# Graph attention kernel, two layers: layer 1's scores as one run of matmuls behind all four G products and a k projection

## What was changed

In the 30 equal steps TensorE's order becomes G chunk 0, 1, 2, 3, k projection of chunk 2, then the scores of all four chunks of G, then q projection of chunk 2. G's chunks 2 and 3 are copied into `k_sb[0]` and `q_sb[0]`, the buffers of layer 0's even chunks, once layer 0's scores of chunk 0 have read them; ScalarE's next copies into these (`k_out(t, 2)`, `q_out(t, 2)`) wait for the last of layer 1's scores. The waits move along with the products. The last step keeps its order and buffers.

```diff
--- before.py
+++ after.py
@@ -204,6 +204,10 @@
 
         def g_bank(c, stage):
             return bank[((2, 3, 0, 1), (0, 1, 4, 5), (6, 7, 3, 2))[stage][c]]
+
+        def g_land(c, stage):
+
+            return (g_sb[0], g_sb[1], k_sb[0], q_sb[0])[c] if stage == STEPS else g_sb[c % 2]
 
         def sa_bank(stage):
             return bank[(4, 3, 0)[stage]]
@@ -544,7 +548,7 @@
                 pe.wait_ge(s["act_g"], nth("act_g", u, c))
                 for g in range(GG):
                     cols_g = slice(g * P, (g + 1) * P)
-                    mm = nc.tensor.matmul(sa_bank(stage)[:, cols_g], g_sb[c % 2][:, cols_g],
+                    mm = nc.tensor.matmul(sa_bank(stage)[:, cols_g], g_land(c, stage)[:, cols_g],
                                           x1_land(u)[:, c, cols_g], start=(c == 0 and g == 0),
                                           stop=(c == C - 1), skip_group_check=True)
                 mm.then_inc(s["pe_sa"], 1)
@@ -762,18 +766,16 @@
                 pe.wait_ge(s["dve_x1"], nth("dve_x1", u, 3))
                 g_whole(u, 0, STEPS)
                 g_whole(u, 1, STEPS)
-                pe.wait_ge(s["dve_max"], nth("dve_max", t, 0))
-                pair_scores(u, 0)
                 pe.wait_ge(s["act_v"], nth("act_v", t, 2))
                 g_whole(u, 2, STEPS)
-                pair_scores(u, 1)
                 pe.wait_ge(s["act_v"], nth("act_v", t, 3))
                 g_whole(u, 3, STEPS)
-                pair_scores(u, 2)
-                pair_scores(u, 3)
+                pe.wait_ge(s["act_g"], nth("act_g", u, 0))
                 project_k(t, 2)
+                pe.wait_ge(s["dve_max"], nth("dve_max", t, 0))
+                for c in range(C):
+                    pair_scores(u, c)
                 project_q(t, 2)
-                pe.wait_ge(s["act_g"], nth("act_g", u, 2))
                 project_k(t, 3)
                 pe.wait_ge(s["act_g"], nth("act_g", u, 3))
                 project_q(t, 3)
@@ -895,7 +897,9 @@
                 act.wait_ge(s["pe_g"], nth("pe_g", u, c))
                 if stage == LAST and c >= 2:
                     act.wait_ge(s["pe_sa"], nth("pe_sa", u, c - 2))
-                nc.scalar.activation(g_sb[c % 2][:, :], g_bank(c, stage)[:, :], ACT.Identity,
+                elif stage == STEPS and c >= 2:
+                    act.wait_ge(s["pe_s"], nth("pe_s", u + 1, 1))
+                nc.scalar.activation(g_land(c, stage)[:, :], g_bank(c, stage)[:, :], ACT.Identity,
                                      bias=u1_c[:, c:c + 1]).then_inc(s["act_g"], 1)
 
             def exp1(u):
@@ -1058,6 +1062,7 @@
                 exps(t, 1, 1)
                 g_out(u, 2)
                 g_out(u, 3)
+                act.wait_ge(s["pe_sa"], nth("pe_sa", u, C - 1))
                 k_out(t, 2)
                 q_out(t, 2)
                 k_out(t, 3)
```

## The program it belongs to

```python
# layer 0: 8 heads of 64
Q, K, V = x @ W_q + b_q, x @ W_k + b_k, x @ W_v + b_v
scores = einsum('bihd,bjhd->bhij', Q, K) / sqrt(64)
scores += a[:, :, None] + c[:, None, :] + b_g + log(adjacency + EPS)
x = einsum('bhij,bjhd->bihd', softmax(scores), V) + x
# layer 1: one head of 512
q, k = x @ Wq + bq, x @ Wk + bk
scores = where(adj == 0, -1e18, einsum('bod,bid->boi', q, k) / sqrt(512))
attn = where(adj == 0, 0, softmax(scores))
x = x + einsum('boi,bie->boe', attn, x) @ Wc
out = layernorm(x) * gamma + beta
```

## Baseline

| | |
|---|---|
| median of three runs | 2262.97 us |
| the profiled execution: its own time | 2261.41 us |
| its span in the trace | 2259.6 us |
| TensorE matmuls busy | 2242.9 us (99%) |
| TensorE weight loads busy | 1867.9 us (83%) |
| VectorE busy | 1795.5 us (79%) |
| ScalarE busy | 1223.5 us (54%) |
| GpSimd busy | 987.3 us (44%) |
| mean granted TensorE clock | 0.998 |
| chain that ended last, TensorE's share | 95% |

### Profiler output for the unedited kernel

How to read it: one execution, slowest core, us unless ns; L and a number is a source line. 1 busy time by engine, 2 the same in 40 slices (tenths; PEclk the granted TensorE clock), 3 DMA queues, 4 the chain that set the end, 5 groups by cost and what they waited for, 6 DMA issues and landing times.

```text
span 2259.6 us, 39345 instructions
## 1 busy us (share of the span) xinstructions
PE 2242.9 (99%) x13258; PEld 1867.9 (83%) x13258; DVE 1795.5 (79%) x5363; ACT 1223.5 (54%) x3489; POOL 987.3 (44%) x1139
## 2 busy tenths in 40 slices
PE   9999999999999999999999999999999999999998
PEld 6788888888888888888888888888888888888886
DVE  6678878878788788887787887878878878878775
ACT  5555555655455555556554555555555545555553
POOL 0244354553445543545534455435454344554343
PEclk9999999999999999999999999999999999999999
DMA  7343333433333333334333433333333334333321
GB/s 244 112 131 108 127 117 126 131 108 128 118 131 125 122 117 127 117 126 131 108 127 111 137 127 124 115 120 124 126 122 116 128 110 138 126 121 119 117 94 57
DMA packets 189658, 277.46 MB, mean 123 GB/s; under 512 B 24592, under 2 KB 126096, under 8 KB 185232
## 3 DMA queue, kind: packets, MB, share of 16 engines
q1 hardware_dynamic: 189168, 274.42, 36.7%
q10 hardware_dynamic: 288, 0.52, 0.1%
HBM read 166.28 MB, written 108.59 MB: 122 GB/s over the span
## 4 chain that ended last, share of the span: by engine, by line
PE 95%; DMA 2%; DVE 2%; SPq 1%; ACT 0%; issue 0%; POOL 0%; DVEq 0%; POOLq 0%
PE bank L252 27%; PE bank L254 26%; PE bank L253 26%; PE bank L505 5%; PE bank L518 5%; PE bank L547 5%; DMA turn_dram<-turned 1%; DMA probsT<-turn_dram 0%; DVE x1n L1250 0%; DVE turned L1180 0%; ACT probs L861 0%; DMA ident<-in_ident_in 0%; SPq L345 0%; DVE probs L1161 0%; SPq L314 0%
## 5 line engine op out<-in xcount | busy, mean ns | idle before, releaser
L1542 POOL TENSOR_TENSOR probs<-probs,rcp 128x512 f32<-128x512 f32 x256 | 290.6, 1152 | 875.3 <-DVE rcp L1171 875.3
L861 ACT ACTIVATE probs<-probs,nmax 128x128 f32<-128x128 f32 x1024 | 397.4, 390 | 162.5 <-DVE nmax L1161 161.0
L1250 DVE STREAM_TRANSPOSE x1n<-x1T 32x512 f32<-32x512 f32 x496 | 348.6, 703 | 38.4 <-DMA out<-x1n 31.0
L1550 POOL TENSOR_TENSOR x_lo<-xT_land,x_hi 128x512 fp32r<-128x512 f32 x124 | 168.9, 1393 | 332.3 <-ACT x_hi L807 332.3
L1161 DVE CUSTOM_DVE_ANT_0 probs<-bank,bias 128x128 f32<-128x128 f32 x1024 | 227.2, 286 | 2.8
L845 ACT ACTIVATE k_sb<-bank,cols 128x512 f32<-128x512 f32 x128 | 88.3, 689 | 220.6 <-PE bank L254 220.5
L252 PE MATMUL bank<-x_hi,wm_hi 128*128 128x512 f32 x512 | 204.9, 400 | 0.0
L252 PE MATMUL bank<-wc_hi,x_hi 128*128 128x512 f32 x512 | 204.3, 399 | 0.0
L252 PE MATMUL bank<-wv_hi,x_hi 128*128 128x512 f32 x512 | 203.2, 397 | 0.2 <-ACT q_sb L850 0.2
L252 PE MATMUL bank<-x_hi,wk_hi 128*128 128x512 f32 x512 | 202.7, 396 | 0.6 <-DVE wm_lo L1097 0.2
L898 ACT ACTIVATE g_sb<-bank,consts 128x512 f32<-128x512 f32 x128 | 87.5, 683 | 213.6 <-PE bank L254 211.4
(11 more groups left out here) (165 smaller groups left out, 5301.8 us busy)
## 6 DMA issues: line engine op xcount, KB each, us to landing
turn_dram<-turned SPq DMA_DIRECT2D x128, 512.0 KB, 2.6
probsT<-turn_dram SPq DMA_DIRECT2D x512, 128.0 KB, 2.6
xn<-in_x SPq DMA_DIRECT2D x126, 256.0 KB, 3.2
xT_land<-in_xT SPq DMA_DIRECT2D x31, 1024.0 KB, 7.3
out<-x1n SPq DMA_DIRECT2D x124, 256.0 KB, 2.0
adj_sb<-in_adj SPq DMA_DIRECT2D x32, 256.0 KB, 3.3
c_rows<-c_dram SPq DMA_DIRECT2D x32, 256.0 KB, 3.2
at_dram<-scratch SPq DMA_DIRECT2D x30, 256.0 KB, 2.0
```

The source lines that it names most:

```text
L861: op = nc.scalar.activation(probs[:, k, :], probs[:, k, :], ACT.Exp, bias=nmax[:, k:k + 1], scale=-1.0, accum_out=sums[:, k:k + 1])
L1250: op = nc.vector.transpose(x1n[b * BLK:(b + 1) * BLK, :, :] .rearrange("p g (c a s) -> p a c g s", c=C, a=P // BLK)[:, a, :, :, :], x1T[a ...
L1542: nc.gpsimd.tensor_tensor(probs[:, half, :], probs[:, half, :], rcp[:, half].unsqueeze(2).to_broadcast([P, HALF, P]), ALU.mult)\
L1550: nc.gpsimd.tensor_tensor(x_lo[:, c, :], xT_land[(t + 1) % 2][:, c, :], x_hi[:, c, :].bitcast(f32), ALU.subtract).then_inc(s["pool_x"], 1)
```

## Timing with the edit

Change in run time: -0.25%.

The changed kernel takes 2256.77 us (median of 12 runs, 2255.24 to 2258.04) where the kernel before takes 2262.62 us (median of 12, 2260.46 to 2264.3): 5.85 us less, a ratio of 0.9975 with a 95% interval of 0.9967 to 0.9983.

A forecast was written before the change was run, and what follows sets the result against it. TensorE, 99% busy, was taken to bound every equal step. Layer 1's scores falling from 3.78 to 3.34 to 3.45 us a step would save 10 to 13 us over 30 steps: 2251.5 us, range 2247.5 to 2257.5.

The forecast's parts named there:

- the wait on the fourth chunk's copy: Layer 1's sixteen-record scores: the last eight wait for ScalarE's copy of G's last chunk, 0.14 us over two runs of eight.
- the price of 32 records in one run: Layer 1's scores joined on TensorE: 3.34 to 3.45 us instead of 3.78, saving 0.33 to 0.44 us a step.
- the returns: TensorE going from the scores' records back to the other matmuls: 0.1 us for the one return left after the change.
- nobody else comes late: Scores end at about 1013.1 us instead of 1010.6; VectorE reads at 1016.10, k's copy started at 1013.68 anyway: no new delay.
- The rival that the prediction named: Sixteen records slow by their own pitch: 32 cost 4.06 us, 0.28 us more a step, 2271 us; slower by over 0.2%: 0.05.

## Looking back

### Why the time fell, and by half of the forecast

**The main cause.** TensorE's stream sets the time, and before the change it lost about 0.17 us in each of 30 steps, 5.2 of the 5.85 us, to one wait: the scores of G's fourth chunk came only eight records (0.9 us) behind the last G product, and their weights are that chunk, which ScalarE was still copying. With that wait alone brought back into the new order (chunks taken as 2, 3, 0, 1, still one run of 32 records) the kernel took 2262.16 us, as much as the kernel before beside it (2262.18), where the same order without the wait took 2256.52. With only the k projection moved between the third and the fourth chunk's scores, four separate runs and the old buffers, the old kernel took 2257.42 us. The kernel before shows the wait itself: in each of the 30 steps the ninth of sixteen records starts 0.162 us behind the eighth and the tenth 0.213 us behind the ninth, where 0.112 us is the pace, and the changed kernel has no such distances there.

**Named rightly: the wait.** The prediction took the wait on the fourth chunk's copy to be part of the loss. It inferred it from sixteen records that cost more than two runs of eight, and from the copy that ended at about the time when its data was wanted (1009.67 us). It sized it at 0.14 us and more. The traces show a step of 69.13 us before and 68.97 us with the wait gone and one return to fp32r more; with 0.013 us for that return the wait costs 0.17 us, 5.2 us in 30 steps. Brought back alone it made the step 0.17 us and the kernel 5.6 us longer.

**Mis-sized: the price of 32 records in one run.** The prediction took 0.81 us, the distance from the start of a run of eight to the start of the fp32r matmul behind it, as the pace of eight records inside a run, and with one return came to 3.34 to 3.45 us for 32, a saving of 0.33 to 0.44 us a step. Inside the run of the changed kernel sixteen records take 1.78 us and the next eight 0.90 us; only the last eight show 0.81 us, because the fp32r matmul behind them starts 0.08 us early and the one after it that much late. The 32 cost 3.59 us, 0.18 us less than the three runs before and not 0.33 to 0.44 us. (The step shrank by 0.20 us; the other 0.02 us lies in the fp32r matmuls behind the scores, where the kernel with the wait has a pitch of 0.236 us and the one without has not.) The 0.91 us of a whole run of eight, which the prediction had also worked out, was close to the pace: four times that is 3.64 us.

**What that mistake hid: the returns.** 0.91 us for a whole run of eight against 0.90 us for eight records inside a run leaves about 0.01 us for going to fp32 and back, and the prediction gave 0.1 us to it. Steps of 68.97 us with four runs and 68.93 us with one make 0.013 us for a return; cutting the run into twelve lengthened the step by 0.07 us and the kernel from 2256.77 to 2259.13 us. So the two returns that the change saves are worth about 30 x 0.027 = 0.8 us. With 5.2 us for the wait that is 6.0 us, and 5.85 us were measured. The split rests on the lengths of the steps; the 0.65 us between the kernel times with four runs and with one (2257.42 and 2256.77 us) is within the spread of either.

**Luck in the range.** The prediction's own terms gave 10 to 13 us less. The measured 5.85 us fell into its range only because the range was wider than the terms, up to 2257.5 us; no term of it led there.

**Right: nobody else comes late.** The prediction let ScalarE's copy of k wait for the scores and VectorE read them later in the stream, at no cost. The scores end 2.5 us later in the stream of a step (a k projection of 2.7 us ahead of them, 0.2 us saved), and VectorE first reads them 2.9 us after TensorE has gone on to the q projection. ScalarE waits 5.60 us for them before it copies k, and TensorE doesn't see it: each step is 0.20 us shorter, as much as the wait and the two returns gave back. The k projection ahead of the scores is not needed: with it behind them the kernel took 2256.52 us.

**The rival that the prediction named** was that sixteen records are slow by their own pace. The run of 32 refutes it: its seventeenth to twenty-fourth records pass at 0.112 us each.

### What to carry to other kernels

Where one engine is busy throughout, look for operands that arrive just in time: put the consumer of a fresh copy, above all a stationary operand, further behind the product than the copy and a weight load take together, by reordering what is already there: here the copy ended 1.1 us after the start of the last matmul of the product (1008.60 and 1007.49 us in the kernel with the wait brought back), and the first weight load of a run starts 0.22 us ahead of its matmul. By an estimate from these two, 1.3 us from that start was needed. 0.9 us of other matmuls was too little and 2.7 us enough; nothing between was tried. Take the pace of a run from its inside, not from a run so short that its last distance is a part of it; the first record behind it must be counted as well. And grouping matmuls of one type is hardly worth extra buffers by itself: here it brought 0.8 of 5.85 us. A wait like this one is looked for in the distances between starts: the profile puts no idle time before the ninth record.

### What the runs showed of the hardware

- A copy that ended when its data was wanted still cost 0.15 us in the stream. With the copy's end at 1008.60 us the next matmul began 0.05 us later, and the one behind it followed after 0.21 us instead of 0.11. The weights of the first were not loaded ahead: load and matmul both start at 1008.65 us. That this is what costs the time is read from these two rows. The Trainium skill, "TensorE: Matmul & The Clock Gate", section "Step-by-step: what each phase is for", says that weight loads are pulled ahead of matmuls in flight, where the row groups do not conflict or the load goes to the background weight buffer. The trace agrees that they are pulled ahead (0.22 us at the start of a run, none behind the wait); which of the two conditions held, no run here shows. The list of TensorE's waits of the kernel before names ScalarE's copy just once, for 0.4 us, though the wait is there in 30 steps: a matmul record of 0.275 us covers the hole of 0.05 us, and only the starts show it.
- A record of a 128x128 fp32 matmul takes 0.112 us in a run, with its own weight load. The Trainium skill, "TensorE: Matmul & The Clock Gate", section "LDWEIGHTS (loading the stationary operand)", gives a load as its number of columns / 1.2 ns, whatever the number of rows, which is an estimate of 107 ns for 128 columns. The trace's loads start 0.112 us apart in a run, near that, but the record of one lasts 0.192 us, so neighbouring records overlap; that the load sets the pace is not shown.
- Going from fp32 to fp32r and back costs about 0.01 us: the first fp32r matmul starts 0.08 us early (0.03 us behind the last record instead of 0.11) and the next ones come 0.1 us late. By the lengths of the steps it is 0.013 us for a return between runs of eight and more records, and 0.006 us with the run cut into twelve.
